# Chunk border of a recurrence: both spread products issued together, both slope copies on ScalarE ahead of the root for tau

**Trace summary.** The page is one execution under the profiler, slowest core; times in us unless marked ns, Lnnn a source line. Parts: engine busy times, 40 slices in busy tenths (PEclk is TensorE's granted clock), DMA queues, the critical chain, the costliest instruction groups (busy, mean ns, idle before and its releaser), DMA issues.

```text
span 1541.3 us, 28506 instructions
## 1 busy us (share of the span) xinstructions
PE 1130.9 (73%) x8460; PEld 800.2 (52%) x8460; DVE 1062.2 (69%) x5221; ACT 845.1 (55%) x2660; POOL 356.2 (23%) x358
## 2 busy tenths in 40 slices
PE   7998998989989983256645655655655565579997
PEld 3665666656657762234433433433443343358995
DVE  3554555555445455898888888889889888955444
ACT  3564565555623431366666666666666666643652
POOL 4676665766720010000000000000000000004214
PEclk9999999999999995555555555555555555579998
DMA  4000000000000213500000000000000000001211
GB/s 173 1 2 1 1 2 1 1 1 1 2 6 15 59 39 67 189 6 9 7 7 9 7 9 7 9 7 7 9 7 8 8 8 8 3 1 52 85 53 53
DMA packets 50377, 36.20 MB, mean 23 GB/s; under 512 B 26784, under 2 KB 46120, under 8 KB 49456
## 3 DMA queue, kind: packets, MB, share of 16 engines
q1 hardware_dynamic: 47728, 30.92, 6.8%
q0 software_dynamic: 1536, 3.15, 0.7%
q10 hardware_dynamic: 960, 0.31, 0.2%
HBM read 18.91 MB, written 13.97 MB: 21 GB/s over the span
## 4 chain that ended last, share of the span: by engine, by line
DVE 43%; PE 13%; issue 3%; ACT 2%; DMA 1%; SPq 0%; DVEq 0%; ACTq 0%; POOLq 0%; POOL 0%
DVE level L1212 12%; DVE partial L1212 8%; DVE slope L1212 8%; DVE step_w L1212 5%; DVE y L1212 4%; PE bank L1000 2%; PE bank L960 2%; PE bank L1015 2%; PE bank L971 2%; PE bank L850 2%; PE bank L841 1%; ACT tau L1838 1%; DVE xw L1209 1%; DVE prods L1212 1%; DVE spread L1209 1%
## 5 line engine op out<-in xcount | busy, mean ns | idle before, releaser
L478 POOL TENSOR_SCALAR probs<-probs,row_stats 128x512 f32<-128x512 f32 (+3 forms) x256 | 273.5, 1083 | 147.4 <-DVE row_stats L1225 147.3
L1830 ACT ACTIVATE w<-level,y 4x2 f32<-4x2 f32 x512 | 151.2, 295 | 182.4 <-DVE y L1212 161.6
L1715 ACT ACTIVATE probs<-masked,row_stats 128x512 f32<-128x512 f32 (+3 forms) x256 | 141.5, 554 | 167.6 <-DVE row_stats L1118 166.8
L1838 ACT ACTIVATE tau<-w,partial,slope 4x1 f32<-4x1 f32 x480 | 185.1, 386 | 80.5 <-DVE partial L1212 39.3
L513 POOL TENSOR_TENSOR rho<-level,neg_half 4x1 f32<-4x1 f32 x1 | 0.5, 537 | 746.0 <-DVE level L1485 746.0
L815 PE MATMUL bank<-kg_all,mem 64*128 64x32 f32 x248 | 59.2, 400 | 147.0 <-ACT mem L1818 147.0
L1212 DVE SCALAR_TENSOR_TENSOR slope<-now,w,slope 4x270 f32<-4x270 f32 (+14 forms) x480 | 150.1, 313 | 11.4 <-ACT slope L1845 11.0
L1212 DVE SCALAR_TENSOR_TENSOR level<-slope,w,partial 4x36 f32<-4x36 f32 (+15 forms) x512 | 117.0, 229 | 24.9 <-DVE partial L1212 1.6
L815 PEld LDWEIGHTS bank<-kg_all,mem 64*128 64x128 f32 x248 | 55.1, 324 | 150.3 <-ACT mem L1818 150.3
L1212 DVE SCALAR_TENSOR_TENSOR partial<-now,step_w,level 4x36 f32<-4x36 f32 (+15 forms) x512 | 116.8, 228 | 17.0
L1118 DVE CUSTOM_DVE_ANT_0 masked<-bank,mask 128x512 f32<-128x512 f32 (+3 forms) x256 | 114.9, 486 | 7.6 <-PE bank L588 6.5
(11 more groups left out here) (311 smaller groups left out, 2451.4 us busy)
## 6 DMA issues: line engine op xcount, KB each, us to landing
scratch_gram<-gram SPq DMA_DIRECT2D x3, 768.0 KB, 3.7
weights<-in_W SPq DMA_DIRECT2D x2, 1024.0 KB, 12.6
weights<-in_we SPq DMA_DIRECT2D x1, 2048.0 KB, 7.5
spare<-in_we SPq DMA_DIRECT2D x1, 2048.0 KB, 12.4
scratch_y<-vT_all SPq DMA_DIRECT2D x8, 256.0 KB, 2.3
scratch_slots<-gm_rows SPq DMA_DIRECT2D x1, 1472.0 KB
now<-tab SPq DMA_DIRECT2D x32, 45.2 KB
now<-scratch_slots SPq DMA_DIRECT2D x5, 256.0 KB, 4.1
```

What stands on the lines that cost most here:

```text
L478: pool.tensor_scalar(probs[:, i % SLOTS, hh, 0:W], probs[:, i % SLOTS, hh, 0:W], row_stats[:, i % 8, hh, 2:3], None, ALU.mult).then_inc(pr ...
L1715: act.activation(probs[:, i % SLOTS, hh, 0:W], masked[:, i % 2, hh, 0:W], ACT.Exp, bias=row_stats[:, i % 8, hh, 0:1], scale=-1.0, accum_ou ...
L1830: act.activation(w[:, :, t:t + 1], level[:, 2 * t + 1:2 * t + 2].unsqueeze(1).to_broadcast([B, 2, 1]), ACT.Sqrt, bias=y[:, t:t + 1], scale ...
L1838: act.activation(tau[:, t + 1:t + 2], w[:, 0, t:t + 1], ACT.Sqrt, bias=partial[:, new:new + 1], scale=slope[:, half, t, new:new + 1]).then ...
```

**Old kernel.**

| what | value |
|---|---|
| time, median of 3 (lowest, highest) | 1540.01 us (1539.94, 1544.11) |
| profiled execution: its own time; its span | 1543.36 us; 1541.3 us |
| busy, share of the span: PE, VectorE, ScalarE, GpSimd | 73%, 69%, 55%, 23% |
| the chain that ended last: VectorE, PE, ScalarE | 43%, 13%, 2% |
| chunk borders with `spread` and slope copies | 31, the first from 651.3 us, the last at 1330.4 us |
| bank 5 product of `spread` at the border near 970 us | PE from 970.47 us, 0.80 us |
| first root for `tau` at that border | ScalarE from 971.33 us, 0.39 us |
| `y` of the chunk's first three steps there | 969.82, 972.54, 973.86 us |

**Task.**

```python
def step(M, kv):
    k_t, v_t = kv
    v_pred = jnp.einsum('bf,bfd->bd', k_t, M)
    surprise = jnp.linalg.norm(v_t - v_pred, axis=-1, keepdims=True)
    delta = k_t[:, :, None] * v_t[:, None, :]
    M = M + eta_c[None, :, None] * surprise[:, :, None] * delta
    return (_ln2(M), None)      # minus mean, over root of variance, of the whole 64x128 matrix
M, _ = jax.lax.scan(step, M0, (kT, vT))
```

**Change tried.** VectorE issues both parts of `spread` one behind the other, ahead of the first `level` and `y`. ScalarE makes both slope copies between its first root `w` and its first root for `tau`; VectorE's copy of bank 7 goes. The semaphore `lin_kept` now counts two a chunk.

```diff
@@ TensorE (two places)
-                    pe.wait_ge(lin_kept, c)
+                    pe.wait_ge(lin_kept, 2 * c)
@@ VectorE
                     spread_out(0, EARLY).then_inc(spread_made, 1)
+                    spread_out(EARLY, CH).then_inc(spread_made, 1)
                     p_0, minus_q = banks[2][0:B, 0:1], banks[2][0:B, CH:2 * CH]
                     dve.wait_ge(products_done, c)
...
                 if c >= 1:
-                    spread_out(EARLY, CH).then_inc(spread_made, 1)
                     dve.tensor_copy(level[:, 2:2 * CH:2], banks[2][0:B, 1:CH])
...
                 carry_eps(-1)
-                if c >= 1:
-                    dve.wait_ge(lin_done, 2 * (c - 1) + 1)
-                    counted(dve.tensor_copy(slope[:, half, 0:EARLY, 1:2 * CH:2],
-                                            banks[7][0:B, 0:EARLY * CH].rearrange("p (t u) -> p t u", t=EARLY)))
                 add_square(0, done)
                 dve.wait_ge(slope_ready, c + 1)
+                if c >= 1:
+                    dve.wait_ge(lin_kept, 2 * c - 1)
                 for t in range(CH):
                     add_linear(t)
...
                     if t == 0 and c >= 1:
-                        dve.wait_ge(lin_kept, c)
+                        dve.wait_ge(lin_kept, 2 * c)
                     turn_slopes(t)
@@ ScalarE
                     act.activation(w[:, :, t:t + 1], ..., ACT.Sqrt, ...).then_inc(w_made, 1)
+                    if t == 0 and c >= 1:
+                        for part, (bank, lo, hi) in enumerate(((banks[7], 0, EARLY), (banks[5], EARLY, CH))):
+                            act.wait_ge(lin_done, 2 * c - 1 + part)
+                            act.activation(slope[:, half, lo:hi, 1:2 * CH:2], bank[0:B, 0:(hi - lo) * CH].rearrange("p (t u) -> p t u", u=CH),
+                                           ACT.Copy).then_inc(lin_kept, 1)
...
-                    if t == 0 and c >= 1:
-                        act.wait_ge(lin_done, 2 * c)
-                        act.activation(slope[:, half, EARLY:CH, 1:2 * CH:2],
-                                       banks[5][0:B, 0:(CH - EARLY) * CH].rearrange("p (t u) -> p t u", u=CH),
-                                       ACT.Copy).then_inc(lin_kept, 1)
```

**Estimate beforehand.** The prediction took the recurrence to be bound by one chain between VectorE and ScalarE, with a long first step at each border. Its terms gave 0.77 us a border, 31 x 0.77 = 24 us less: 1516 us, range 1512 to 1523.

**After the run.** New time over old: 0.9865, so faster.

The changed kernel takes 1520.23 us (1518.32 to 1522.64 in four runs) against 1540.26 us before: ratio 0.9865, interval 0.9843 to 0.9887, that is 20.0 us less (17 to 24 us by the interval). The profiled execution took 1521.23 us with a span of 1519.2 us.

What follows compares the result with a forecast made beforehand.

Steps and rivals of the forecast that it cites:

- The moved spread falls into VectorE's wait for TensorE: Ahead of a border's first level row: the second spread falls mostly into a 0.17 us wait, delaying that row 0.1 us at most.
- The partial row comes 0.4 us earlier: First step at a border: 0.26 + 0.24 - 0.1 = about 0.4 us earlier, near 970.65 instead of 971.05.
- The `level` row follows the partial row by 0.34 us: First step at a border: the row keeps its 0.34 us distance and goes from 971.39 to about 971.0.
- TensorE's second product ends near 970.6: At a border: it follows the first product at about 969.8; ScalarE's copies (0.33 and 0.2 us) end near 970.9 to 971.0.
- The turn of the slopes starts near 971.2: First step at a border: no longer waiting, it starts near 971.2 instead of 971.99, saving 0.7 to 0.8 us.
- the 0.77 that the sum used: Gain in us at each border, by which the next y moves earlier; 31 x 0.77 = 24 us in all.
- The way to a slower kernel: At a border: product over 1 us late, tau ends near 972.7, second y 0.2 us later, 1546 us; chance of slower 0.03.

**Why the prediction was right, and which of its terms were off.**

**The main cause.** At each of 31 chunk borders VectorE's turn of the slopes came late in the first step of the recurrence: it waited 0.35 us, 11.0 us in all, for ScalarE's larger slope copy, which stood behind the root for tau, and the partial row, which that root needs, was held back by the second spread and by VectorE's own copy. The change takes 0.73 us out of that step: from the start of the border's work to the `y` of the second step it went from 3.84 to 3.11 us, and 31 x 0.73 = 22.6 us agrees with the 22.3 us by which 30 chunks of the profiled executions are shorter. Along the chain, the partial row starts 0.39 us earlier (2.35 to 1.96), the `level` row behind it follows 0.10 us later than it did (0.44 in place of 0.34), and the turn follows that row 0.43 us sooner (0.17 in place of 0.60, no wait being left). Three steps, each measured by a kernel that has one more of them, make up the 0.73 us:

- the second spread ahead of the first `level` row, alone: 0.26 us (3.84 to 3.58);
- with it, the smaller slope copy (bank 7, the first four steps) on ScalarE in place of VectorE: 0.13 us more (3.58 to 3.45);
- with both, the larger copy (bank 5, the other twelve) ahead of the root for tau in place of behind it: 0.34 us more (3.45 to 3.11).

The times are in that order too: 1540.65, 1535.44, 1529.2 and, in runs of another set, 1520.23 us. Runs of one kernel lie 3 to 11 us apart, so that the single steps are read from the timelines better than from these times.

**The forecast** was 24 us less, 1516 us with a range of 1512 to 1523; measured were 20.0 us less, 1520.23 us. Point by point:

- *The moved spread falls into VectorE's wait for TensorE.* Right, and better than said: it was to make the first `level` row late by 0.1 us at most, and cost 0.01 us.
- *The partial row comes 0.4 us earlier, from 0.26 us for the spread and 0.24 us for VectorE's copy, less 0.1 us.* It came 0.39 us earlier, but by luck: two terms were mis-sized and cancelled. The spread cost 0.01 us in place of 0.1, and taking the copy away was worth 0.13 us, not 0.24. Without the copy the partial row waits for the result of the row ahead of it and starts 0.24 us behind that row (1.72 to 1.96 in the changed kernel); with the copy between them it was 0.37 us. The copy lay half in time that was lost anyway.
- *The `level` row follows the partial row by 0.34 us.* This term was too small: 0.44 us. The row got one more semaphore to wait for, that of the smaller copy. The trace names ScalarE's copy as what ended 0.19 us of idle time there, but that copy had ended long before: in the kernel with the spread left in its old place the smaller copy ended 0.88 us ahead of the `level` row (962.65 against 963.53) and the larger one began only 0.03 us before it, and the row started 0.43 us behind the partial row all the same. With that wait alone put ahead of the partial row (one run), ScalarE's copies standing where they stood, the distance fell to 0.33 us. The cost goes with the wait, not with ScalarE being late: the three kernels that have this wait on the row show 0.43 or 0.44 us, the three that do not 0.33 or 0.34. The Trainium skill, Perfetto Trace Analysis, section Identifying Dependency Chains, says that an instruction that waits on several engines may get separate wait instructions ahead of it; the row waits on VectorE's own semaphores and on ScalarE's, and the trace agrees only in so far as the added wait showed as time (0.44 us with it, 0.34 us without), though it lists no such instruction.
- *TensorE's second product ends near 970.6, 1.9 us after the border's start, and ScalarE's copies end just when the partial row allows tau.* Right: the product ended at 1.83 us and the copies at 2.22 us, the partial row at 2.20, and tau starts at 2.24, the same as with the larger copy put back behind it.
- *The turn of the slopes starts near 971.2 in the border of the kernel before*, 2.5 us after the border's start: it started at 2.57, and the next `y` moved by 0.73 us in place of the 0.77 that the sum used. That is some 1 us of the 4 us by which the forecast gain was too large. The other 2 to 3 us lie within the scatter, and no run traces them further: the profiled executions are 22 us apart (1543.36 and 1521.23), the medians 20, with an interval of 17 to 24. Outside the recurrence too executions differ by some us: the first border began at 648.1 us in one kernel of this study and at 652.9 in another, with the same work ahead of it.
- *The way to a slower kernel, ScalarE waiting ahead of tau for a product over 1 us later than reckoned*, did not arise, since the product came on time. A milder form was measured: with the spread left in its old place the product ended at 2.56 us, 0.7 us later than reckoned, and ScalarE did wait 0.84 us for the product, and tau started 0.22 us later than before the change (2.85 against 2.63), yet it ended at 3.21, before its use at 3.54. That kernel was still 10 us faster (1530.66 against 1540.65).

**What to carry to other kernels.**

Where two engines hand a chain back and forth, look in the timeline for the operation that ended the wait of the long step, and ask what stands ahead of *that* on its own engine: here a copy that the chain needed stood behind a root that had 0.82 us to spare (it ended 3.02 us after the border's start, its use began at 3.84). Moving work into a wait and reordering the other engine belong together: each alone gave 0.26 and 0.30 us a border, both 0.73. A step of the sum that comes out right can still be two errors that cancel: 0.4 us forecast and 0.39 measured hid a copy priced at nearly twice its worth. When an operation is taken off an engine, count the start-to-start distance of its neighbours and what the later one must wait for in any case, not the slot that it filled.

**What the runs showed of the hardware.**

- A further semaphore wait on a VectorE instruction costs time even when the semaphore was set well before: 0.10 us on the `level` row (0.34 to 0.44, and 0.43 where the copy that sets the semaphore had ended 0.88 us earlier), 0.07 us on the partial row when the wait was put there (0.24 to 0.31, the copy having ended 0.26 us earlier).
- VectorE starts an instruction 0.13 us behind one of 0.20 us if it waits for nothing (959.28 to 959.41 from `y` to the next row), but 0.24 us behind it if it waits for its result (959.87 to 960.11). The Trainium skill, VectorE: DVE Perf Modes, section The DRAIN you can't avoid, reports a chain of eight copies that took the same time with a semaphore after each as with one at the end. It does not say whether each copy also waited for the one ahead; where an instruction here does, the rows differ, 0.24 us against 0.13 us, and for these small operations the measurement decides.
